# Reordering the lead of an 8-core attention kernel: maxima, exponentials, extra products and stores

**Profile.** The page is one execution under the profiler, slowest core; times in us unless marked ns, Lnnn a source line. Parts: engine busy times, 40 slices in busy tenths (PEclk is TensorE's granted clock), DMA queues, the critical chain, the costliest instruction groups (busy, mean ns, idle before and its releaser), DMA issues.

```text
span 434.8 us, 9491 instructions; the slowest of 8 cores (432.1 to 434.8 us)
## 1 busy us (share of the span) xinstructions
PE 412.8 (95%) x3165; PEld 150.1 (35%) x3165; DVE 373.3 (86%) x1102; ACT 376.9 (87%) x627; POOL 335.2 (77%) x281
## 2 busy tenths in 40 slices
PE   6979987699999999999999999999999999999995
PEld 3655822233332333333233323333333233333343
DVE  4897798779999999999999999999989899997873
ACT  2746897579999999999999999999999999997751
POOL 5031588769888988898889888888989898887760
PEclk9999996579999999999999999999999999999998
DMA  6997338100101101010101010101010101001100
GB/s 175 285 338 280 72 89 178 47 6 11 38 20 25 29 18 36 13 35 11 38 12 37 9 38 12 35 11 42 7 44 2 45 10 38 1 10 40 34 2 8
DMA packets 25159, 23.75 MB, mean 55 GB/s; under 512 B 18681, under 2 KB 21795, under 8 KB 24600
## 3 DMA queue, kind: packets, MB, share of 16 engines
q1 hardware_dynamic: 25112, 23.16, 19.8%
HBM read 19.55 MB, written 3.51 MB: 53 GB/s over the span
## 4 chain that ended last, share of the span: by engine, by line
PE 81%; DVE 7%; SPq 5%; DMA 3%; ACT 2%; issue 1%; DVEq 0%; ACTq 0%
PE o_ps L1250 27%; PE t_ps L1227 14%; PE s_ps L1195 13%; PE t_ps L1234 12%; PE s_ps L1203 5%; PE s_ps L1227 2%; PE s_ps L1111 2%; SPq L424 2%; SPq L385 1%; DMA x_rows<-in_x 1%; PE s_ps L1144 1%; DVE o_rows L1021 1%; PE s_ps L1212 1%; PE t_ps L1296 1%; ACT ring L747 1%
## 5 line engine op out<-in xcount | busy, mean ns | idle before, releaser
L564 POOL TENSOR_TENSOR ring<-ring,adj_sb 124x682 f32<-124x682 f32 (+1 forms) x176 | 286.6, 1629 | 50.0 <-ACT ring L747 47.8
L747 ACT ACTIVATE ring<-t_ps 124x842 f32<-124x842 f32 x176 | 154.2, 876 | 16.8 <-PE t_ps L1234 12.1
L1250 PE MATMUL o_ps<-ring,v_sb 124*9 124x339 f32 (+4 forms) x1408 | 133.3, 450 | 0.9 <-DVE ring L1009 0.8
L988 DVE CUSTOM_DVE_ANT_0 diff<-s_ps,diff 128x512 f32<-128x512 f32 x171 | 117.2, 686 | 2.4 <-issue 2.4
L1227 PE MATMUL t_ps<-q_ops,k_ops 64*128 64x512 f16 (+1 forms) x440 | 109.9, 390 | 0.4 <-ACT ring L747 0.2
L687 ACT ACTIVATE diff<-s_ps 128x512 f32<-128x512 f32 x171 | 102.5, 599 | 4.2 <-PE s_ps L1195 3.2
L978 DVE TENSOR_REDUCE part_max<-s_ps 128x1 f32<-128x330 f32 x171 | 84.7, 495 | 0.9 <-PE s_ps L1203 0.8
L1212 PE MATMUL s_ps<-k_ops,q_ops 63*128 63x512 f16 x171 | 76.9, 450 | 0.9 <-DVE part_max L988 0.5
L1195 PE MATMUL s_ps<-pair_ops,q_ops 63*128 63x512 f16 x171 | 74.8, 437 | 1.0 <-ACT diff L687 1.0
L1009 DVE TENSOR_TENSOR ring<-s_ps,adj_sb 124x512 f32<-124x512 f32 x88 | 60.8, 691 | 13.4 <-ACT s_ps L752 12.4
L1009 DVE TENSOR_TENSOR ring<-t_ps,adj_sb 124x512 f32<-124x512 f32 x88 | 60.7, 689 | 12.7 <-ACT t_ps L752 11.6
(11 more groups left out here) (210 smaller groups left out, 350.2 us busy)
## 6 DMA issues: line engine op xcount, KB each, us to landing
adj_sb<-in_adj_t SPq DMA_DIRECT2D x2, 2708.0 KB, 23.9
k_ops<-k_split SPq DMA_DIRECT2D x68, 42.3 KB, 1.9
q_ops<-q_split SPq DMA_DIRECT2D x32, 84.6 KB, 2.4
adj_sb<-in_adj_t SPq DMA_DIRECT2D x1, 2031.0 KB, 33.6
ring<-in_wqk SPq DMA_DIRECT2D x1, 1024.0 KB, 11.4
ring<-in_adj_mine SPq DMA_DIRECT2D x1, 1001.0 KB, 11.2
v_sb<-v_rows SPq DMA_DIRECT2D x17, 47.6 KB
o_cols<-o_sb SPq DMA_DIRECT2D x45, 11.9 KB
```

The costliest lines, as they stand in the source:

```text
L564: tt(probs[t][A, cols], probs[t][A, cols], adj[A, t, cols], ALU.mult).then_inc(pool_probs, 1)
L747: nc.scalar.activation(probs[i][A, 0:EDGES[2]], pair_ps[A, 0:EDGES[2]], ACT.Exp, scale=SCALE).then_inc(exp_done, 1)
L988: nc.vector.tensor_tensor_reduce(out=d, in0=max_ps(m)[0][1], in1=d, scale=1.0, scalar=LOWEST, op0=ALU.add, op1=ALU.max, accum_out=part_max ...
L1250: ins = mm(o_ps[32 * c:32 * c + VROW, at:at + w], v_sb[b][0:ROWS, t * VROW:(t + 1) * VROW], probs[t][0:ROWS, c0:c0 + w], start=t == 0, sto ...
```

**Starting point.**

| what | value |
|---|---|
| time, median of 3 runs | 436.83 us (436.7 to 436.85) |
| the profiled execution's own time | 436.72 us |
| its span on the slowest core | 434.8 us |
| TensorE matmul busy | 412.8 us (95%) |
| VectorE, ScalarE, GpSimd busy | 86%, 87%, 77% |
| one product of GpSimd, 124 x 682 elements | 1629 ns |
| VectorE's three products of the 96 queries (L1062) | 1.82 us |
| TensorE's idle time before the top maximum's transpose (L1317, at 66.78 us) | 2.14 us |
| chain that ended last | TensorE 81%, VectorE 7%, SyncE's queue 5%, DMA 3%, ScalarE 2% |

**Computes.**

```python
h = jnp.maximum(_layernorm(x), 0.0)              # x: 1354 x 128
x = x + gnn_layer_0(h, adj)                      # hyperbolic layer, adj: 1354 x 1354
h = jnp.maximum(_layernorm(x), 0.0)
q = (h @ Wq.T).reshape(128, n, 8)                # n = 1354; k and v alike
a = einsum('dnh,dmh->dnm', q, k) * 128 ** -0.5
a = softmax(a + adj + adj, axis=2)               # 128 heads of 1354 x 1354
x = x + einsum('dnm,dmh->dnh', a, v).reshape(n, 1024) @ Wo.T
```

**Change tried.** VectorE computes one adjacency maximum more ahead of the blocks (while it would wait for the transposes) and two instead of one behind the first row block. ScalarE runs one `exp_adj` ahead of the block copies and one ahead of the first projection's copies. GpSimd begins its splits only when the blocks are ready, clears `o_t` at the start, and multiplies the 96 queries' probabilities, which VectorE did. The top maximum is found two turns earlier, head 0's turn is the fifth instead of the fourth and its negated maximum is joined right behind it. SyncE places both negated maxima ahead of the third batch of stores. The second stage of the projections lies in the ring from tile 3 on instead of tile 0, and ScalarE's wait for all stores moves to tile 3 of head 1. The dummy matmuls (`warm`, one in each of the first four turns) keep their number; three write another bank.

```diff
--- before.py
+++ after.py
@@ -84,9 +84,10 @@
 VROW = H + 1
 LEAD = 4
 EXPS_AFTER = ((6,), (2, 5, 6))
-MAXIMA_AFTER = ((4,), (1, 3, 4))
+MAXIMA_AFTER = ((4, 4), (1, 3, 4))
 EARLY_MAXIMA = 3
-EXTRA_TURN = 3
+EXTRA_TURN = 4
+LATE_TILE = 3
 V_TURN = 9
 
 
@@ -126,7 +127,7 @@
 
 def weighed_before(h):
 
-    return len(EXTRA_TILES) + (h - 1) * TILES if h else 0
+    return (h - 1) * TILES
 
 
 def parts_before(h):
@@ -192,7 +193,7 @@
 
         stage_words = 2 * H * D + H * D // 2
         stage = []
-        for words in (in_ring(stage_words), ring[:, 0:stage_words]):
+        for words in (in_ring(stage_words), ring[:, LATE_TILE * N:LATE_TILE * N + stage_words]):
             halves = words.bitcast(F16)
             stage.append([halves[:, a * D * H:b * D * H].rearrange("p (r j) -> p r j", r=2 * H) for a, b in ((0, 2), (2, 4), (4, 5))])
         x_rows = sb("x_rows", [P, TILES, D])
@@ -298,7 +299,7 @@
         evens_ready, pairs_maxed = sem("evens_ready"), sem("pairs_maxed")
         neg_max_ready = sem("neg_max_ready")
         shifted_ready, exp_done = sem("shifted_ready"), sem("exp_done")
-        vec_probs, side_probs, pool_probs = sem("vec_probs"), sem("side_probs"), sem("pool_probs")
+        vec_probs, side_probs, pool_probs, extra_probs = sem("vec_probs"), sem("side_probs"), sem("pool_probs"), sem("extra_probs")
         tile_summed, sums_copied = sem("tile_summed"), sem("sums_copied")
         sums_stored = [sem(f"sums_stored{b}") for b in range(2)]
         o_early, o_loaded, recip_ready, normed = sem("o_early"), sem("o_loaded"), sem("recip_ready"), sem("normed")
@@ -439,13 +440,13 @@
             sp.wait_ge(v_stored[0], 16)
             for h in range(2):
                 load_v(h)
-            for i in (1, 2):
-                store_qk(i)
-                store_v(i)
-
+            store_qk(1)
+            store_v(1)
             for h in range(2):
                 sp.wait_ge(neg_max_ready, h + 1)
                 place_neg_max(h)
+            store_qk(2)
+            store_v(2)
 
             for i in (1, 2):
                 for w in range(3):
@@ -506,6 +507,7 @@
             pads = [buf[:, N:PADN] for buf in k_ops] + [buf[:].bitcast(F32) for buf in q_ops + pair_ops] + [buf[:] for buf in v_sb + part_max]
             for part in pads:
                 nc.gpsimd.memset(part, 0.0).then_inc(pads_set, 1)
+            nc.gpsimd.memset(o_t[:], 0.0).then_inc(o_pads_set, 1)
             pool.wait_ge(xt_ready, len(ROW_BANKS))
             pool.wait_ge(w_loaded, 32)
             nc.gpsimd.tensor_tensor(wpair_sb[:], wqk_sb[:, 1, :, 1::2], wqk_sb[:, 1, :, 0::2], ALU.subtract).then_inc(wpair_ready, 1)
@@ -538,11 +540,12 @@
             for t in range(TILES):
                 pool.wait_ge(adj_max_ready, t + 1)
                 ts(adj_shift[A, t:t + 1], adj_max[A, t:t + 1], -2.0, None, ALU.mult).then_inc(adj_shift_ready, 1)
+                if t == EARLY_MAXIMA:
+                    pool.wait_ge(blocks_ready, 1)
                 if t >= EARLY_MAXIMA:
                     split_adj(t - EARLY_MAXIMA)
             for t in range(TILES - EARLY_MAXIMA, TILES):
                 split_adj(t)
-            nc.gpsimd.memset(o_t[:], 0.0).then_inc(o_pads_set, 1)
             pool.wait_ge(adj_split, TILES)
             pool.wait_ge(e_ready, TILES)
 
@@ -555,6 +558,10 @@
             pool.wait_ge(key_weight_ready, 1)
             for h in range(2):
                 weigh_v(h)
+            for c, (t0, t1) in enumerate(EXTRA_TILES):
+                pool.wait_ge(exp_done, c + 1)
+                part = probs_extra[A, t0:t1, :]
+                tt(part, part, adj[A, t0:t1, N - EXTRA:N], ALU.mult).then_inc(extra_probs, 1)
             for h in range(1, HEADS + 1):
                 for t in range(TILES):
                     if t == V_TURN and h < HEADS:
@@ -614,6 +621,13 @@
                     ins = nc.scalar.activation(adj[A, t, cols], adj[A, t, cols], ACT.Exp, bias=adj_shift[A, t:t + 1], scale=2.0)
                 ins.then_inc(e_ready, 1)
 
+
+            exps = [0]
+
+            def next_exp():
+                if exps[0] < TILES:
+                    exp_adj(exps[0])
+                    exps[0] += 1
 
             for b, t0, n in ROW_BANKS:
                 act.wait_ge(rows_turned, b + 1)
@@ -656,6 +670,7 @@
             answer(own("th"), own("rn"), ACT.Tanh)
             answer(own("un"), own("un2"), ACT.Sqrt)
             load_table(ACT.Exp)
+            next_exp()
 
             act.wait_ge(mine_turned, 1)
             act.wait_ge(mine_loaded, 32)
@@ -688,13 +703,7 @@
 
 
             act.wait_ge(ones_set, 2)
-            exps = [0]
-
-            def next_exp():
-                if exps[0] < TILES:
-                    exp_adj(exps[0])
-                    exps[0] += 1
-
+            next_exp()
             for k in range(2):
                 for c in range(7):
                     high_part(k, c)
@@ -722,10 +731,6 @@
                 if u < TILES:
                     next_exp()
                 if u == TILES + 1:
-
-                    for i in range(len(STORES)):
-                        for w in range(3):
-                            act.wait_ge(qk_stored[i][w], 16)
                     act.wait_ge(neg_top_ready, 1)
                     act.wait_ge(adj_max_ready, TILES)
                     nc.scalar.activation(key_weight[A, :], adj_max[A, :], ACT.Exp, bias=neg_top[A], scale=2.0).then_inc(key_weight_ready, 1)
@@ -743,6 +748,10 @@
                         act.wait_ge(tile_summed, 1)
                     if i == (LAG if h < HEADS else LAST_LAG):
                         copy_sums(h - 1)
+                    if (h, i) == (1, LATE_TILE):
+                        for stored in qk_stored:
+                            for w in range(3):
+                                act.wait_ge(stored[w], 16)
                     act.wait_ge(shifted_ready, parts_before(h) + 2 * i + 1)
                     nc.scalar.activation(probs[i][A, 0:EDGES[2]], pair_ps[A, 0:EDGES[2]], ACT.Exp, scale=SCALE).then_inc(exp_done, 1)
                     if after_tile(h, i):
@@ -945,6 +954,7 @@
             link(recip(own("r"), own("un")))
             for s in range(2):
                 ts(mine_h[M, s, :], mine_x[M, s, :], own_mv[M, s, 0:1], own("r")[:, s:s + 1], ALU.subtract, ALU.mult).then_inc(mine_ready, 1)
+            next_maximum()
             dve.wait_ge(mine_turned, 1)
             link(ts(block_t[:, 0, :].rearrange("p (s r) -> p s r", s=2),
                     s_ps[:, 0, 0:2 * D].rearrange("p (s r) -> p s r", r=D)[:, :, 0:HALF], 0.0, None, ALU.max))
@@ -967,7 +977,7 @@
             for k in range(2):
                 for c in range(5):
                     low_part(k, c)
-                    if c in MAXIMA_AFTER[k]:
+                    for _ in range(MAXIMA_AFTER[k].count(c)):
                         next_maximum()
 
 
@@ -1036,16 +1046,17 @@
                 pair_maximum(h, s)
                 next_maximum()
 
-                if u == 3:
+                if u == 1:
                     dve.wait_ge(adj_max_ready, TILES)
                     nc.vector.reduce_max(top_max[A], adj_max[A], AX_X).then_inc(top_max_ready, 1)
-                elif u == 5:
+                elif u == 3:
                     dve.wait_ge(top_turned, 1)
                     nc.vector.tensor_reduce(top_one[:], adj_ps[0:1, 0:ROWS], AX_X, ALU.max, negate=True).then_inc(top_found, 1)
-                elif u == 7:
+                elif u == EXTRA_TURN:
+                    join_parts(0)
+                elif u == 5:
                     dve.wait_ge(top_spread, 1)
                     ts(neg_top[:], adj_ps[:, P:P + 1], 2.0, None, ALU.mult).then_inc(neg_top_ready, 1)
-                    join_parts(0)
             join_parts(1)
 
             def first_lead(first, last):
@@ -1055,12 +1066,8 @@
 
             first_lead(1 + TILES, 2 + TILES)
 
+            first_lead(2 + TILES, len(FIRST_MAXIMA))
             dve.wait_ge(e_ready, TILES)
-            for c, (t0, t1) in enumerate(EXTRA_TILES):
-                dve.wait_ge(exp_done, c + 1)
-                part = probs_extra[A, t0:t1, :]
-                tt(part, part, adj[A, t0:t1, N - EXTRA:N], ALU.mult).then_inc(vec_probs, 1)
-            first_lead(2 + TILES, len(FIRST_MAXIMA))
 
             for h in range(1, HEADS + 1):
                 for i in range(TILES):
@@ -1105,10 +1112,10 @@
         def _(pe):
             mm = nc.tensor.matmul
 
-            def warm(n):
+            def warm(n, bank=adj_ps):
 
                 for i in range(n):
-                    mm(adj_ps, ident[:], o_rows[0][:].rearrange("p c j -> p (c j)")[:, 0:BANK], start=True, stop=True)
+                    mm(bank, ident[:], o_rows[0][:].rearrange("p c j -> p (c j)")[:, 0:BANK], start=True, stop=True)
 
 
             pe.wait_ge(ident_set, 2)
@@ -1269,7 +1276,7 @@
 
                 if c == 0:
                     pe.wait_ge(v_weighted, 1)
-                pe.wait_ge(vec_probs, c + 1)
+                pe.wait_ge(extra_probs, c + 1)
```

(6 more changed lines are left out.)

**Outcome.** The edit hardly moved the run time (-0.41%).

| | before | after |
|---|---|---|
| time, median | 436.83 us (7 runs, 436.14 to 437.27) | 435.07 us (7 runs, 433.88 to 436.18) |
| ratio | | 0.9959, 95% interval 0.9942 to 0.9977 |
| span of the slowest core in the profiled execution | 434.8 us (core 6) | 431.9 us (core 3) |
| median core's span in it | 433.55 us | 430.3 us |

The kernel is 1.8 us faster, less than half of the 4.6 us forecast. The profiled execution of after is the fastest of its seven (433.88 us), so the pair of traces may flatter the change: the median core's span in it is 3.25 us shorter. Executions in which the cores of one die showed a lower granted clock and took some per cent longer are left out of every ratio and median here.

The account below looks back on a forecast made before the run. SyncE's queue was taken to bound the lead from about 64 us; about 5 us won less 1.1 us for late blocks, about 4, plus 0.5 to 1.5 us from the clock, gave 432.2 us, range 429.8 to 435.2.

Parts of the forecast that it names:

- From 64 us SyncE's queue bounds the lead: Lead from about 64 us: SyncE's queue binds, through a 3.17 us store and the 2.77 us placing of the first negated maximum.
- The joined maxima near 68 and 75 us: VectorE's turns of maxima in the lead: first joined maximum near 68 us, second near 75.
- Placing and freed engines bring head 1's first scores forward by about 5 us: Head 1's first scores, at 82.38 us before: about 5 us earlier through the placing and freed GpSimd and VectorE.
- The exponential ahead of the block copies costs 1.1 us: ScalarE before the block copies at 40.12 us: one 1.47 us exponential starts the projections and all behind about 1.1 us later.
- With TensorE's 2 us wait for the top maximum gone, the clock gives another 0.5 to 1.5 us: First steps of head 1, at half clock: without TensorE's 2 us wait, part runs at full clock, worth 0.5 to 1.5 us.
- GpSimd is free near 78 and takes 2.6 us for the products: GpSimd in the lead: free near 78 us instead of 82.3, then 2.6 us for the 96 queries' products, VectorE's 1.8.
- TensorE keeps the shift to the end: After head 1's first steps: TensorE sets a steady pace to the end, so the time won earlier is kept.
- The way to the other side: Tile 3 of head 1: ScalarE's wait for the late third batch swallows the gain, 1.1 us loss remains, 438 us; slower 0.06.

**Why the prediction was wrong: right direction, 1.8 us in place of 4.6.**

**The main cause.** Ahead of head 1's second pass two paths ran side by side and ended almost together: the turns of maxima on VectorE and ScalarE, and SyncE's queue with its stores and the placing of the negated maxima. The change shortens both, and either alone pays little or nothing. With the stores' order alone the time was 0.9996 of before (0.9982 to 1.0010); with all the rest but the stores' order it was 1.0000 (0.9987 to 1.0014); with both it is 0.9959 (0.9942 to 0.9977), 1.8 us. The span of the median core (from its first to its last instruction, in the middle of the eight cores) tells the same: 433.6 us before, 433.25 with the order alone, 433.7 with all the rest, 430.8 with both. In the traces, the turns (from ScalarE's first relu to head 1's join, the reduction in which VectorE makes that head's negated maxima) went from 19.82 to 17.08 us; with the old order of stores the 96 queries' scores then stood 2.80 us behind that join, waiting for a placing, and with the new one 0.10.

**"From 64 us SyncE's queue bounds the lead": failed.** This was read from the chain of waits of the slowest core, where the placing came 1.11 us behind the join. Over the eight cores that wait was 0.09 to 1.11 us, 0.37 in the median. The chain named one of two paths that were less than half a microsecond apart on five of the eight cores. The queue's 3.17 us store and 2.77 us placing were real, but beside them ran the turns, and with the placings moved ahead and nothing else changed they still ended where they had (19.82 us).

**"The joined maxima near 68 and 75 us": right.** On the core that was read head 0's join moved from 72.60 to 67.12 us and head 1's from 76.98 to 75.23; in the median over the cores the latter moved from 77.00 to 75.21, 1.8 us.

**"Placing and freed engines bring head 1's first scores forward by about 5 us": over-sized, in the part behind the join.** With head 1's join 2 us earlier and 1.1 us of late blocks already in that, the forecast left about 2 us to be won between join and first scores (82.38 less 76.98 is 5.4 us; 78.4 less 75 is 3.4). That stretch went from 5.40 to 3.84 us on the core that was read, but from 4.59 to 3.91, 0.68 us, in the median: what was priced was the worst core's loss. On the one core the first scores came 3.3 us earlier net of the late blocks (82.38 to 79.07), near the forecast 4; in the median over the cores they came 2.2 us earlier (81.31 to 79.10).

**"The exponential ahead of the block copies costs 1.1 us": right in kind, a little large.** The projections start 0.87 us later after the layer norm (4.78 for 3.91). Of that, 0.69 is the exponential, by the run without it. But it isn't a plain loss: without it the turns took 0.75 us longer, because one more of them ran at ScalarE's pace (1.84 us for a turn with an exponential in it, 1.03 to 1.11 for one without), and the time was the same (0.9962). The prediction booked the cost as a term by itself and had the return inside its 5 us.

**"With TensorE's 2 us wait for the top maximum gone, the clock gives another 0.5 to 1.5 us": over-sized, and not by the way that was named.** The wait for the top maximum did not go, it shrank, from 2.14 to 1.09 us of TensorE's idle time. The granted clock still fell: it stood at 0.50, TensorE's 1.2 GHz level, all through 72 to 84 us on all eight cores of both kernels. It did come back sooner: in 84 to 88 us it was 0.50 on seven cores before and 0.66 on the eighth, and 0.55 to 0.91 after; in 88 to 92 us it was 0.58 to 1.00 before and 1.00 on every core after. From the first scores to the first copy of sums, where a sooner return would show, the median went from 11.62 to 11.30 us: 0.3 us. No run changed the clock alone, so even this 0.3 need not be all its own.

**"GpSimd is free near 78 and takes 2.6 us for the products": right.** Its own rate gives 2.5 us for them (1629 ns x 1056 / 682). It reached the weighting of the values at 77.4 us on core 6 and at 77.69 on core 3 of the changed kernel, and the products took 2.50 us, where VectorE had taken 1.82. The Trainium skill (GPSIMD Engine Reference, section "4.1 Engine selection") advises against GpSimd for elementwise work, at about half VectorE's speed for two inputs. Here the ratio was 1.4, and with VectorE on the longest path, putting the products back on it lengthened join to first scores from 3.91 to 4.43 us, the stretch up to the first copy of sums by 1.16 us in all, and the median core's span from 430.8 to 431.9. The move is a larger part of the gain than the prediction gave it, though the times alone do not settle it (0.9968 and 0.9959, inside the intervals).

**"TensorE keeps the shift to the end": right.** From the layer norm to the first copy of sums the median core's stretch shortened by 2.95 us (55.76 to 52.81), and the median core's span by 2.8 us (median of 34 executions of before 433.6, of the seven of after 430.8). The time is the slowest core's, and its span moved about as much: 435.4 to 432.7 us in the mean of the same executions. The timed median moved by 1.8, against seven executions of before with a median of 436.83 us; 34 later ones had 437.39, and against those the changed kernel's 435.07 is 2.3 us less. The spans of those seven were not recorded but for one, so whether they were fast by chance stays open; the ratio's interval (0.9942 to 0.9977, or 1.0 to 2.5 us) covers both figures. By either the 4.6 us were not reached: 1.8 us at the join, 0.7 behind it and 0.3 up to the first copy are what the cores show.

**The way to the other side** (the late stores hold up ScalarE at tile 3 of head 1) didn't come about: the last of those stores to the operands was issued from 79.03 to 82.06 us on core 3, and the steps of head 1 went on from 80.12; between 82 and 92 us ScalarE's waits there were for TensorE's scores (3.6 us in all) and none for a store.

**What to carry to other kernels.**

A chain of waits names one path; before pricing its removal, look how far behind the second one ends, and look at it on every core, since the slowest core is slowest because of what it alone waits for. Two paths that end together have to be shortened together: either half, tried alone, measured as nothing in the time here and would have been thrown away. Where the slowest core's time settles nothing, the median core's span over many executions can: with the stores' order alone it was 0.35 us shorter, with the times at 0.9996. Work moved into another engine's wait has its cost and its return in different places; book both before calling it a gain or a loss.

**What the runs showed of the hardware.**

One store, the third of the third batch, held SyncE's queue for 2.5 to 3.2 us in its issue alone (over the eight cores of the kernel before; 2.8 to 3.2 over those of the changed one), while the first batch's same store, of 72 KB in place of 180, took 0.29 us. Its size alone does not explain it: of the same batch the first store, twice as large (360 KB), took 0.36 us and the second, of the same 360 KB, 1.43. What makes the later ones of a batch so long is not shown. Whatever stands behind such a store in the queue goes out that much later, here the placing. And the granted clock was back to full at different times on cores that did the same work: in 84 to 88 us it was 0.64 on core 3 and 0.89 on core 6 of the same execution.
